# Split LSTM products by weight part, and move the softmax division, the normalisation and the head merge of the experts

### What does this kernel compute?

```python
h = _ln(relu(x @ ew1 + eb1) @ ew2 + eb2, eg, ebeta)
q, k, v = split(h @ aiw + aib)                      # 16 heads of 16
o = softmax(q k^T * SCALE) v                        # full attention over 2048 tokens
h = o @ aow + aob
# LSTM forward, and one backward over the reversed tokens
def step(carry, xt):
    h, c = carry
    zg = xt @ Wi + h @ Wh + b
    i, f, g, o = split(zg, 4)
    c = sigmoid(f) * c + sigmoid(i) * tanh(g)
    h = sigmoid(o) * tanh(c)
    return ((h, c), h)
# two gated layers and a decoder follow
```

### Which lines change?

Three parts.

(a) LSTM. The state tile gets a second copy. Copy 0 holds the high parts alone, copy 1 high and low side by side as before. One VectorE instruction writes the high parts into both (16 results a partition instead of 8). TensorE multiplies copy 0 with the weights' low parts once `high_made` is there, and copy 1 with the weights' high parts once `state_made` is there; the product of the low state with the low weights is no longer made. The factor on the output gate (`opened`) moves from VectorE to ScalarE, between the gates and the seeding. VectorE's loop is written in another form, with the same order of instructions.

```diff
-                        pe.wait_ge(sems["seeded"][d], s + 2 * AHEAD)
-                        pe.wait_ge(sems["state_made"][d], s + 1)
-                        for n, (e, k, part, half) in enumerate(passes):
+                        for made, kind, part in (("high_made", 0, 1), ("state_made", 1, 0)):
+                            pe.wait_ge(sems[made][d], s + 1)
+                            for n, (e, k, half) in enumerate(passes):
...
-                                                        state[:, d, at:at + ROWS * HALVES],
+                                                            state[:, d, kind, at:at + ROWS * HALVES],
...
+                                    act.wait_ge(sems["gated"][d], s * 2 + 1)
+                                    nc.scalar.activation(opened[:, d, :], gates[:, d, 2 * UNITS:3 * UNITS], ACT.Copy, scale=held[:, :])
...
-                            nc.vector.tensor_scalar(opened[:, d, :], gate(d, 2), held[:, :], None, ALU.mult).then_inc(dve_step[d], 1)
-                            nc.vector.tensor_tensor(columns(d, 0), units(opened[:, d, :]), units(squashed[:, d, :]), ALU.mult)
+                    nc.vector.tensor_tensor(columns(d, 0), twice(opened[:, d, :]), twice(squashed[:, d, :]),
+                                                    ALU.mult).then_inc(sems["high_made"][d], 1)
...
-                            nc.vector.tensor_tensor(columns(d, 1), units(h[:, d, :]), columns(d, 0),
+                    nc.vector.tensor_tensor(columns(d, 1)[:, 1, :, :], units(h[:, d, :]), columns(d, 0)[:, 1, :, :],
                                             ALU.subtract).then_inc(sems["state_made"][d], 1)
```

```diff
+                for i in range(TILES):
+                    nc.vector.bn_stats(stats[:, i, :], h[:, i, :]).then_inc(c.stepped, 1)
+                for i in range(TILES):
+                    dve.wait_ge(c.stepped, i + 1)
+                    nc.vector.bn_aggr(pair[:, i, :], stats[:, i, :]).then_inc(c.reduced, 1)
...
+                for i in range(TILES):
+                    nc.vector.tensor_scalar(h[:, i, :], h[:, i, :], pair[:, i, 0:1], std[:, i:i + 1], ALU.subtract,
+                                            ALU.mult).then_inc(c.scored, 1)
...
+                    pe.wait_ge(c.scored, 4 * (b + 1))
...
+                    nc.scalar.activation(hT[:, k, b * BLK:(b + 1) * BLK], c.psum[:, j, :], ACT.Identity,
+                                         scale=norm[:, 0, k:k + 1], bias=norm[:, 1, k:k + 1])
```

```diff
-        divide_by_sums(c, oT, loads + [(bo[:, :], a["attn_out_b"][e])])
-        dense_features(c, lambda k, b: oT[:, k, b * BLK:(b + 1) * BLK], lambda k, m: wo[:, k, m * P:(m + 1) * P], GROUPS, KT,
+        merge_heads(c, oT, wo, bo, hT, loads + [(bo[:, :], a["attn_out_b"][e])],
...
+                        if unit > 1 and m == INVERT_AT:
+                            invert(unit - 2)
...
+                for unit in range(1, BLOCKS):
+                    if unit > 1:
+                        give(unit - 2)
                     sp.wait_ge(c.turned, unit)
                     highest.place(sp, unit)
+                    take(unit - 1)
+                give(BLOCKS - 2)
+                take(BLOCKS - 1)
+                give(BLOCKS - 1)
```

More of the change, by code:

```diff
@@ L177, in normalize, with normalize_turned, _ @@
     c.clear()
+def normalize_turned(c, h, hT, norm, loads):
+    nc = c.nc
+    stats_dim, pair_dim = 6, 2
+    with ExitStack() as mem:
+        stats = c.sb(mem, "n_stats", [P, TILES, stats_dim])
+        pair = c.sb(mem, "n_pair", [P, TILES, pair_dim])
+        var = c.sb(mem, "n_var", [P, TILES])
+        std = c.sb(mem, "n_std", [P, TILES])
+        jobs = [(b, k) for b in range(BLKS) for k in range(KT)]
+        with nc.Block() as block:
+            @block.sync
+            def _(sp):
+                for to, frm in loads:
+                    sp.dma_start(to, frm).then_inc(c.loaded, 16)
+                sp.wait_ge(c.loaded, 16 * len(loads))
+            @block.vector
+            def _(dve):
+                for i in range(TILES):
[3 more added lines that the diff above has]
+                    nc.vector.bn_aggr(pair[:, i, :], stats[:, i, :]).then_inc(c.reduced, 1)
+                dve.wait_ge(c.reduced, TILES)
+                nc.vector.tensor_scalar(var[:, :], pair[:, :, 1], EPS, None, ALU.add).then_inc(c.vectored, 1)
+                dve.wait_ge(c.activated, 1)
+                nc.vector.reciprocal(std[:, :], std[:, :]).then_inc(c.vectored, 1)
+                dve.wait_ge(c.vectored, 2)
+                for i in range(TILES):
+                    nc.vector.tensor_scalar(h[:, i, :], h[:, i, :], pair[:, i, 0:1], std[:, i:i + 1], ALU.subtract,
+                                            ALU.mult).then_inc(c.scored, 1)
+            @block.tensor
+            def _(pe):
+                for j, (b, k) in enumerate(jobs):
+                    pe.wait_ge(c.scored, 4 * (b + 1))
+                    for q in range(4):
+                        last = nc.tensor.transpose(c.psum[:, j, q * P:(q + 1) * P], h[:, 4 * b + q, k * P:(k + 1) * P], c.ident[:, :])
+                    last.then_inc(c.transposed, 1)
+            @block.scalar
+            def _(act):
+                act.wait_ge(c.vectored, 1)
+                nc.scalar.activation(std[:, :], var[:, :], ACT.Sqrt).then_inc(c.activated, 1)
+                act.wait_ge(c.loaded, 16 * len(loads))
+                for j, (b, k) in enumerate(jobs):
+                    act.wait_ge(c.transposed, j + 1)
+                    nc.scalar.activation(hT[:, k, b * BLK:(b + 1) * BLK], c.psum[:, j, :], ACT.Identity,
+                                         scale=norm[:, 0, k:k + 1], bias=norm[:, 1, k:k + 1])
+        c.clear()
@@ L747 @@
 PROB_SLOTS = 12
+INVERT_AT = 24
 LEAD = 14
@@ L789, in expert_front @@
                 loads = [(w1[:, :], a["enc_w1"][e]), (b1[:, :], a["enc_b1"][e]), (w2[:, :, :], a["enc_w2"][e])]
-                loads += [(rows[:, j, :], wide(a[n][e])) for j, n in enumerate(("enc_b2", "enc_g", "enc_beta"))]
+                loads += [(rows[:, :], wide(a["enc_b2"][e]))]
                 dense_features(c, lambda k, b: xT[:, b * BLK:(b + 1) * BLK], lambda k, m: w1[:, m * P:(m + 1) * P], 1, KT,
@@ L794, in expert_front @@
                 dense_tokens(c, lambda k, i: hid[:, k, i * P:(i + 1) * P], lambda k, n: w2[:, k, :], KT, [W],
[L795 to L800, removed]
+                             lambda i, n: h[:, i, :], plus=lambda i, n: rows[:, :])
+                normalize_turned(c, h, hid, norm,
+                                 [(win[:, :, :], a["attn_in_w"][e]), (bin_[:, :], wide(a["attn_in_b"][e])),
+                                  (bqk[:, :], a["attn_qk_b"][e]), (norm[:, :, :], a["enc_norm"][e])])
                 balance_heads(c, win, bin_, bqk, norm)
@@ L859, in input_projections, with merge_heads @@
         c.clear()
-def divide_by_sums(c, oT, loads):
+def merge_heads(c, oT, wo, bo, hT, loads, later):
     nc = c.nc
-    CUT = GROUPS * T // 32
     with ExitStack() as mem:
         sel = c.sb(mem, "d_sel", [P, GH, 32])
[L868 to L871, removed]
         with nc.Block() as block:
@@ L882, in _ @@
             def _(sp):
-                for h in range(GH):
-                    sp.dma_start(sums[32 * h:32 * h + 32, :], rows[h]).then_inc(c.loaded, 16)
+                sp.wait_ge(c.vectored, 1)
                 for to, frm in loads:
+                    sp.dma_start(to, frm).then_inc(c.loaded, 16)
+                for to, frm in later:
                     sp.dma_start(to, frm).then_inc(c.loaded_odd, 16)
[L887 to L890, removed]
+                sp.wait_ge(c.loaded_odd, 16 * len(later))
             @block.tensor
@@ L894, in _ @@
                 pe.wait_ge(c.pooled, 2)
[L895 to L900, removed]
+                for b in range(BLKS + 1):
+                    for g in range(GROUPS if b < BLKS else 0):
+                        j = GROUPS * b + g
+                        if j >= 4:
+                            pe.wait_ge(c.reduced, j - 3)
+                        nc.tensor.matmul(c.psum[:, j % 4, :], sel[:, :, :].rearrange("p h m -> p (h m)"),
+                                         oT[:, g, b * BLK:(b + 1) * BLK], start=True, stop=True).then_inc(c.multiplied, 1)
+                    if b == 1:
+                        pe.wait_ge(c.loaded, 16 * len(loads))
+                    for m in range(KT if b else 0):
+                        j = KT * (b - 1) + m
+                        pe.wait_ge(c.reduced, GROUPS * b)
+                        if j >= 4:
+                            pe.wait_ge(c.evacuated, j - 3)
+                        for g in range(GROUPS):
+                            last = nc.tensor.matmul(c.psum[:, 4 + j % 4, :], wo[:, g, m * P:(m + 1) * P],
+                                                    oT[:, g, (b - 1) * BLK:b * BLK], start=(g == 0), stop=(g == GROUPS - 1))
+                        last.then_inc(c.scored, 1)
@@ L902, in _ @@
             @block.vector
             def _(dve):
```

(87 more changed lines are left out.)

53 lines of the change are left out of this document (23 added, 30 removed).

### What does the profiler show before the change?

The page is one execution under the profiler, slowest core; times in us unless marked ns, Lnnn a source line. Parts: engine busy times, 40 slices in busy tenths (PEclk is TensorE's granted clock), DMA queues, the critical chain, the costliest instruction groups (busy, mean ns, idle before and its releaser), DMA issues. The chain is left out here.

```text
span 15359.1 us, 1234531 instructions
## 1 busy us (share of the span) xinstructions
PE 13390.0 (87%) x551472; PEld 9604.6 (63%) x551472; DVE 10389.7 (68%) x42306; ACT 5778.6 (38%) x21940; POOL 943.3 (6%) x4275
## 2 busy tenths in 40 slices
PE   6999599797997978999999999999999999999965
PEld 5556322223223227888888888888888888888832
DVE  4885695793966946666666666666666666666612
ACT  3224284482762832333333333333333333333321
POOL 0000000000000000010010010100101001010000
PEclk8998799898998989999999999999999999999988
DMA  0000101102002020000000000000000000000011
GB/s 5 17 20 1 22 1 47 30 1 71 6 17 60 1 76 13 10 9 8 10 11 10 7 11 10 11 8 8 11 10 11 7 10 11 10 10 8 7 35 36
DMA packets 226460, 254.40 MB, mean 17 GB/s; under 512 B 35920, under 2 KB 202305, under 8 KB 217921
## 3 DMA queue, kind: packets, MB, share of 16 engines
q1 hardware_dynamic: 213280, 219.53, 5.0%
q10 hardware_dynamic: 6144, 12.60, 0.5%
q0 software_dynamic: 6688, 17.84, 0.4%
HBM read 138.16 MB, written 84.97 MB: 15 GB/s over the span
## 5 line engine op out<-in xcount | busy, mean ns | idle before, releaser
L1367 PE MATMUL banks<-l_wh,l_state 128*16 128x128 f16 x524288 | 8047.9, 219 | 824.5 <-DVE l_state L1439 637.9
L1367 PEld LDWEIGHTS banks<-l_wh,l_state 128*16 128x16 f16 x524288 | 7369.6, 90 | 1502.8 <-DVE l_state L1439 780.0
L1388 ACT ACTIVATE l_gates<-l_z 128x24 f32<-128x24 f32 x4096 | 912.1, 223 | 4913.6 <-DVE l_z L1424 4895.6
L985 DVE TENSOR_REDUCE r_best<-banks 128x2 f32<-128x1024 f32 x2048 | 2400.2, 1218 | 52.1 <-PE banks L978 28.0
L1197 ACT ACTIVATE t_probs<-banks 128x512 f32<-128x512 f32 x4096 | 2122.5, 605 | 379.0 <-PE banks L1148 373.2
L1427 DVE TENSOR_TENSOR l_kept<-l_gates,l_cell 128x8 f32<-128x8 f32 x4096 | 685.4, 167 | 1195.8 <-ACT l_gates L1388 1195.8
L1422 DVE STREAM_TRANSPOSE l_turned<-banks 128x128 f32<-128x128 f32 x4096 | 1296.3, 316 | 284.7 <-PE banks L1367 180.8
L1435 DVE TENSOR_TENSOR l_state<-l_opened,l_squashed 128x8 f16<-128x8 f32 x4096 | 805.0, 197 | 823.9 <-ACT l_squashed L1396 823.0
L1453 POOL COPY l_past<-l_h 128x8 f32 x4096 | 809.2, 198 | 7999.7 <-DVE l_state L1439 7999.3
L1148 PE MATMUL banks<-g_qs,g_ks 49*128 49x512 f16 x4096 | 1241.7, 390 | 55.7 <-ACT t_probs L1197 37.4
L1396 ACT ACTIVATE l_squashed<-l_cell 128x8 f32<-128x8 f32 x4096 | 855.7, 209 | 1087.4 <-DVE l_cell L1431 1087.4
(11 more groups left out here) (262 smaller groups left out, 7952.8 us busy)
## 6 DMA issues: line engine op xcount, KB each, us to landing
projections<-p_stage SPq DMA_DIRECT2D x128, 512.0 KB, 3.2
l_xin<-projections SPq DMA_DIRECT2D x1024, 64.0 KB
g_qs<-r_turned SPq DMA_DIRECT2D x1024, 0.2 KB
hidden_states<-l_past POOLq DMA_DIRECT2D x128, 128.0 KB, 3.3
b_past<-hidden_states SPq DMA_DIRECT2D x16, 1024.0 KB
m_weights<-in_L_ffn_w SPq DMA_DIRECT2D x192, 64.0 KB, 1.8
g_qs<-f_oT SPq DMA_DIRECT2D x96, 64.0 KB, 2.8
g_ks<-f_oT SPq DMA_DIRECT2D x96, 64.0 KB, 3.6
```

What stands on the lines that cost most here:

```text
L985: return c.nc.vector.tensor_reduce(self.best[:, unit % 2, 2 * m:2 * m + 2], c.psum[:, 4 + 2 * (m % 2):6 + 2 * (m % 2), :], AX, ALU.max)
L1367: last = nc.tensor.matmul(c.psum[32 * j:32 * j + ROWS * HALVES, d, 0:COLS], state[:, d, at:at + ROWS * HALVES], wh[:, part, d, e, k, first ...
L1388: nc.scalar.activation(gates[:, d, 0:3 * UNITS], z[:, d, 0:3 * UNITS], ACT.Sigmoid, scale=1 / PRODUCT).then_inc(sems["gated"][d], 1)
```

### How fast was the old version?

| what | value |
|---|---|
| profiled execution, its own time | 15360.74 us |
| span of the profile | 15359.1 us |
| mean granted TensorE clock | 0.959 |
| TensorE matmul busy | 13390.0 us (87%) |
| VectorE busy | 10389.7 us (68%) |
| ScalarE busy | 5778.6 us (38%) |
| TensorE products of the LSTM (L1367), x524288 | 8047.9 us busy, 824.5 us idle before them, 637.9 us of it ended by VectorE's L1439 |
| seeding of a bank by ScalarE (L1392), x4096 | 1075.1 us, 262 ns each |
| VectorE `opened` (L1432), x4096 | 924.1 us, 226 ns each |
| LSTM half steps between 7000 and 12000 us | 2316 |
| division by the sums and output projection, fourth expert, from the end of the attention | 5512.95 us (memset of `f_wo`) to 5543.37 us (last product of VectorE) |

### What happened to the run time?

Faster: a run takes 6.1% less time than it did.

The kernel after takes 14425.8 us (median of 4 runs, 14382.24 to 14450.23), the kernel before 15356.8 us (4 runs). The ratio is 0.9391, with a 95% interval of 0.9367 to 0.9415: 6.1% faster, 931 us, where 262 us were forecast.

What follows compares the result with a forecast made beforehand. VectorE's chain of 2.09 us a half step was taken as nearly the LSTM's only bound. Savings of 150 + 92 + 5 + 16, 263 us, gave 15095 us, 8 times in 10 between 14970 and 15220.

Steps and rivals of the forecast that it cites:

- 113 us forecast: Outside the LSTM: gains of 92 us for normalisation, 5 for two loads and 16 for the sums.
- VectorE, with its fixed waits for ScalarE, is nearly the only bound; it needs 2.09 us from transpose to transpose: LSTM half step: VectorE nearly alone sets the time, 2.09 us between transposes, with the subtraction freeing TensorE at the end.
- The late start comes back as 180.8 us of transposes that wait for TensorE: LSTM: TensorE's late start returns as VectorE transposes waiting for it, 180.8 us in all.
- The early start takes away most of 180.8 us: LSTM: TensorE starting about 0.28 us earlier removes most of those waits; LSTM about 150 us less.
- The other 100 us of idle time before the transposes: LSTM: the early start perhaps also removes some of the other 100 us before the transposes.
- The factor on the output gate was hidden behind the tanh, its move takes nothing from VectorE: LSTM: moving the factor to ScalarE leaves VectorE's own 2.09 us unchanged, since the tanh hid it.
- the forecast's route to a slower kernel: LSTM: extra ScalarE instruction delays the tanh 0.1 us every half step, 410 us more, about 15650 us; slower 0.07.
- The cost of the wider state product: LSTM, VectorE: the doubled product costs perhaps 0.01 us, 40 us in all.
- TensorE's own work is 1.96 us, so it has little slack: LSTM: TensorE's work is 8047.9 us over 4096 half steps, 1.96 us each, leaving little slack.
- Normalisation, 92 us forecast: Normalisation and transposes: 40.0 us an expert falls to an estimated 17 us, 4 x 23, 92 us less.
- Sums and merge, 16 us forecast: End of attention: only the 1.75 us reciprocal and one stage boundary go, about 4 us an expert, 16 us.
- The 5 us forecast for two loads that go: Beside normalisation: two loads that go save a few us, entered as 5 us in the sum.

### Why was the prediction wrong?

The direction was right and the size was not: 15095 us were forecast, at least 14970, and 14425.8 us were measured. The stages ahead of the LSTM were sized about right in sum (113 us forecast, 131 us between the two profiles); the LSTM was not.

**Main cause of the measured outcome.** 791 of the 931 us come from the LSTM, where a half step fell from 2.163 to 1.970 us. Before, the two directions ran in a closed loop over two engines: from VectorE's transpose to the end of its subtraction 2.12 us, 0.10 us until TensorE's first weight load, 1.80 us of loads for 128 products, and 0.23 us from the last load to the next transpose of that direction. That is 4.25 us for two half steps, or 2.13 us each, against 2.16 us measured; most of the rest is a pause at the turn of VectorE's own loop, told below. The change releases TensorE at the end of the state product instead of the end of the subtraction. With that release put back where it was, and all else as after, the kernel took 15020.0 us and its half step 2.123 us: the early start is worth 594 us by the times, and 626 us over the LSTM alone. The other 165 us of the LSTM are three parts that no run separates at this point: the factor that moved from VectorE to ScalarE, the new form of VectorE's loop, and the wider state product, which costs a little. With the factor alone put back on VectorE the kernel took 14637.6 us, 212 us more (242 us over the LSTM); it is worth that much only where the early start has already made VectorE's chain the limit. The loop form is worth at most some 120 us, by an estimate: the 0.03 us between 2.13 and 2.16 over 4096 half steps.

**"VectorE, with its fixed waits for ScalarE, is nearly the only bound; it needs 2.09 us from transpose to transpose": wrong, and this is the step that failed.** The 2.09 us was read as VectorE's own time because no idle time stood in front of the transpose. It held a wait for TensorE. VectorE's instructions overlap: a transpose that waits for nobody starts 0.09 us after the start of the 0.20 us subtraction, as the trace after shows, and up to about 0.11 us of a wait is covered by the instruction still running and shows as no idle time. In the trace before, over one round of eight half steps, the transposes started 0.26, 0.17, 0.22, 0.21, 0.13, 0.31, 0.52 and 0.09 us after the start of the subtraction. With the subtraction 1.92 us behind the transpose, VectorE's own chain was 2.01 us, and the half step of 2.163 us was 0.15 us longer, 630 us in all. TensorE's own idle time of 824.5 us before its products was the sign that was passed over: two engines that both wait, each for the other, are in a loop.

**"The late start comes back as 180.8 us of transposes that wait for TensorE": a misread row.** It is 514 waits and not 4096:

```profile
its engine sat idle before it (us, times) until:
  PE banks L1367: 180.8, 514
```

They are one in eight, of 0.35 us each: the 0.52 us of the round above, at the first instruction of VectorE's loop body. That transpose starts 0.58 us after TensorE's last weight load for it, where a true wait ends after 0.23 us. So about 0.35 us of it belongs to the turn of VectorE's own loop, though the page names TensorE, and the pause is absent from every kernel with the new loop form, even from the one with the late start. That its cause is the loop's turn is read from its place and from this; no run changed the loop form alone. The waits that TensorE did cause, 0.17, 0.08, 0.13, 0.12, 0.04, 0.22 and 0.08 us of the same round, are about 0.10 us a half step, 430 us in all, of which the page shows as idle time at most the 104 us that it does not put down to TensorE.

**"The early start takes away most of 180.8 us", 150 us in the sum: right that it takes away waits for TensorE, wrong in where they stood and in size.** It measured 594 us, 626 us over the LSTM. The other 100 us of idle time before the transposes went too: 284.7 us became 15.2 us.

**"The factor on the output gate was hidden behind the tanh, its move takes nothing from VectorE": wrong.** The state product starts 1.64 us behind the transpose with the factor on VectorE and 1.57 us without, though the factor's row ends before the tanh's does. Its move was worth 212 us beside the early start; beside the late start it was not measured alone. That it fits on ScalarE was right: the tanh starts 0.03 us after the cell ends, before and after, so the forecast's route to a slower kernel, a tanh pushed back by 0.1 us in every half step, did not open. The cost of the wider state product was right too: the subtraction starts 0.29 us behind it where it was 0.28 us, 0.01 us as forecast.

**"TensorE's own work is 1.96 us, so it has little slack": it has more than its busy share shows.** The weight loads of the kernel before took 1.80 us a half step. After the change the profile has TensorE's products 99% busy in the LSTM, and yet 32 of 128 products could be left out with the half step at 1.969 instead of 1.970 us. Its weight loads tell it: 1.78 us of work and 0.18 us of waiting a half step. The Trainium skill, "Perfetto Trace Analysis", section "Identifying the Most-Contended Engine", says that matmul busy time is a poor measure of nearness to the limit and that the busy share of the weight loads is the better one; the trace agrees, with 99% against 91%. The same section takes occupancy as a fair measure for VectorE. Here the measurement decides otherwise: VectorE is 66% busy in this stretch and sets the period, since its idle time is waits for ScalarE within its own ordered list. Taking its subtraction of 0.20 us out as well brought the half step from 1.969 to 1.749 us.

**What binds now.** VectorE's chain of 1.96 us from transpose to transpose. The loop is close behind: 1.80 us to the end of the state product, 0.06 us to the first weight load, 1.78 us of loads and 0.23 us to the transpose make 3.87 us, or 1.94 us a half step. Each part alone meets another limit: with the factor moved and the late start kept, the loop holds the half step at 2.123 us; with the early start and the factor kept on VectorE, its chain holds it at 2.029 us.

**Normalisation, 92 us forecast:** 40.0 us became 16.6 us an expert, 94 us in all. **Sums and merge, 16 us forecast:** 33 us, the term of the front that was sized too low. The reciprocal shrank from 1.75 to 0.25 us and a stage boundary went, as forecast. The forecast gave the trips of the sums nothing, but they carry one unit now: a return took 1.7 us from issue to landing with 2 KB a transfer, where it took 4.0 us with 32 KB. The first product of the merge starts 9.9 us after the last copy of the attention starts, where it was 16.2 us. The 5 us forecast for two loads that go cannot be told: the same front took 5606.5 to 5650.9 us in seven profiles.

### What carries over to other kernels?

Where two engines hand work back and forth and both show idle time for each other, add up the whole loop, hand overs included, before calling either the bound; there each part of the loop counts half per half step. A release moved forward by 0.28 us would give 0.14 us; 0.153 us a half step were measured here, as TensorE's first load also came 0.06 instead of 0.11 us behind the release. Find an engine's own period from the spacing of instructions that follow each other without any wait, not from idle time: with pipelined instructions a wait shorter than the overlap leaves no idle time in the row, and of some 430 us of waits for TensorE most stayed hidden here. Divide the idle time of a group by the number of its waits before giving it a cause: 180.8 us over 514 waits among 4096 transposes pointed at a loop of eight half steps and not at TensorE. Where such a pause exists, put the turn of the loop in front of an instruction that has to wait anyway. Then ask what the next limit is: here VectorE's own chain stood at 2.03 us with the factor still on it, right under the loop, and only the factor's move lowered it to 1.96.

### What did the runs show of the hardware that was not expected?

- In the kernel before, the first transpose of VectorE's loop body started some 0.35 us later than TensorE's end alone would explain, once in eight half steps. With the body beginning at the wait for the gates, one half step in eight was 2.01 instead of 1.96 us, so most of the pause lay under that wait.
- 128 products of 128 columns into four strips of PSUM took 1.78 us of weight loads, 14 ns each, while the row of one product gives 219 ns; the mean of a row says nothing of the rate when products overlap.
- ScalarE's copy of 8 columns scaled by a value from memory took 301 ns, its tanh of 8 columns 209 ns and its sigmoid of 24 columns 223 ns.
- A VectorE instruction with its wait, whose row ends 0.10 us before the event that the next one waits for, still came with a start of that next one 0.07 us later (1.64 against 1.57 us behind the transpose).
- Sixteen statistics instructions over 256 columns took 5.32 us, and the sixteen that combine them 1.15 us, 72 ns each; one pass over the same 4096 columns took 4.42 us.
